# Graph attention: products ten steps behind the scores in place of eleven, and gathers that wait for half a ring slot

**Profiler page.** The page is one execution under the profiler, slowest core; times in us unless marked ns, Lnnn a source line. Parts: engine busy times, 40 slices in busy tenths (PEclk is TensorE's granted clock), DMA queues, the critical chain, the costliest instruction groups (busy, mean ns, idle before and its releaser), DMA issues. The chain is left out here.

```text
span 1342.0 us, 24483 instructions
## 1 busy us (share of the span) xinstructions
PE 1120.0 (83%) x5659; PEld 828.5 (62%) x5659; DVE 1084.7 (81%) x2307; ACT 835.7 (62%) x3252; POOL 819.8 (61%) x849
## 2 busy tenths in 40 slices
PE   6959799998788899887998888899866663999994
PEld 4527577776666677665776666677645552565652
DVE  7758999999899999997999999999984982053545
ACT  3421388898688879787898878888854321323230
POOL 5557277777777777777777777777634644022133
PEclk9979999999899999998999999999979665999997
DMA  7476378888788878887888778887812444336330
GB/s 198 144 227 178 99 204 220 224 217 209 199 218 222 217 202 214 208 215 204 212 219 218 210 201 222 215 210 207 216 56 72 132 142 155 93 98 180 98 86 16
DMA packets 167497, 237.47 MB, mean 177 GB/s; under 512 B 40112, under 2 KB 134017, under 8 KB 167406
## 3 DMA queue, kind: packets, MB, share of 16 engines
q1 hardware_dynamic: 123310, 130.22, 34.3%
q0 software_dynamic: 41216, 103.67, 30.4%
q10 hardware_dynamic: 2880, 2.66, 0.6%
HBM read 189.57 MB, written 48.91 MB: 178 GB/s over the span
## 5 line engine op out<-in xcount | busy, mean ns | idle before, releaser
L1507 ACT ACTIVATE e_prod<-gathered_rows,e_prod 128x64 f32<-128x64 f32 x2728 | 670.4, 334 | 5.7
L1078 POOL DMA_INDIRECT gathered_rows<-d_xl,e_idx x576 | 548.5, 952 | 187.8 <-issue 160.9
L1452 PE MATMUL bank<-e_prod,e_selt 128*128 128x260 f32 x1408 | 362.6, 403 | 46.8 <-ACT e_prod L1507 21.8
L1452 PEld LDWEIGHTS bank<-e_prod,e_selt 128*128 128x128 f32 x1408 | 269.2, 198 | 112.4 <-issue 47.2
L1398 PE MATMUL bank<-e_xr,e_sel 128*128 128x256 bf16 x2112 | 293.7, 276 | 12.4 <-DVE e_sel L1144 12.4
L1403 PE MATMUL bank<-gathered_rows,ident 128*128 128x256 f32 x704 | 221.8, 398 | 51.9 <-DMA gathered_rows<-d_xl,e_idx 49.2
L1398 PEld LDWEIGHTS bank<-e_xr,e_sel 128*128 128x128 bf16 x2112 | 206.4, 99 | 80.8 <-issue 18.0
L1169 DVE TENSOR_REDUCE e_score<-e_edge 128x16 f32<-128x1024 f32 x176 | 212.5, 1207 | 0.3
L1403 PEld LDWEIGHTS bank<-gathered_rows,ident 128*128 128x128 f32 x704 | 109.4, 196 | 66.6 <-DMA gathered_rows<-d_xl,e_idx 58.6
L1946 POOL DMA_INDIRECT out_dram<-f_out,f_index x32 | 45.2, 1414 | 160.0 <-DVE f_out L2061 155.2
L1152 DVE TENSOR_TENSOR e_edge<-bank,gathered_rows 128x512 f32<-128x512 f32 x176 | 118.8, 675 | 23.7 <-PE bank L1403 23.7
(11 more groups left out here) (315 smaller groups left out, 1092.3 us busy)
## 6 DMA issues: line engine op xcount, KB each, us to landing
e_xr<-d_xr SPq DMA_DIRECT2D x176, 192.0 KB
d_hist<-e_acc SPq DMA_DIRECT2D x176, 130.0 KB
e_drow<-d_rel SPq DMA_DIRECT2D x176, 128.0 KB
w_rows<-in_L_ffn_w_dram SPq DMA_DIRECT2D x16, 1024.0 KB, 7.2
gathered_rows<-d_xl,e_idx POOLq DMA_INDIRECT x576, 4.3
d_in<-lambda_w SPq DMA_DIRECT2D x18, 350.7 KB
e_rows<-d_rows SPq DMA_DIRECT2D x22, 192.5 KB
x_rows<-in_x_dram SPq DMA_DIRECT2D x8, 512.0 KB, 5.5
```

The costliest lines, as they stand in the source:

```text
L1078: pool.indirect_dma_start(xl[:, q.slot * G + g, :], None, m.d_xl, bass.IndirectOffsetOnAxis(ap=column, axis=0)).then_inc(gathered[q.slot], 16)
L1452: last = pe.matmul(ps_agg[b], selt[:, b, g, :], flat(prod[:, b, g, :, :]), start=(g == 0), stop=(g == G - 1))
L1507: last = act.activation(prod[:, b, g, h, 0:HEAD], xl[:, q.slot * G + g, h * HEAD:h * HEAD + HEAD], ACT.Copy, scale=prod[:, b, g, h, HEAD:H ...
```

**Old kernel.**

| What | Value |
| --- | --- |
| Median of 3 runs | 1346.47 us (1344.91 to 1346.56) |
| The profiled execution, its span | 1343.73 us, 1342.0 us |
| TensorE busy, weight loads | 1120.0 us (83%), 828.5 us |
| VectorE busy | 1084.7 us (81%) |
| ScalarE busy | 835.7 us (62%) |
| GpSimd busy | 819.8 us (61%) |
| TensorE, all edge matmuls of one quad at full clock (640.1 to 642.7 us) | 2.6 us |
| VectorE in a step that closes nothing | 4.2 us |

**Computes.**

```python
def gat(x, src, dst):                      # 2500 nodes, 80000 edges sorted by dst, 4 heads of 64
    xl = (x @ W_l).reshape(N, HEADS, HEAD_DIM)
    xr = (x @ W_r).reshape(N, HEADS, HEAD_DIM)
    e = xl[src] + xr[dst]
    e = jnp.where(e >= 0, e, NEG_SLOPE * e)
    score = jnp.einsum('ehd,hd->eh', e, att)
    m = jax.ops.segment_max(score, dst, num_segments=N)
    ex = jnp.exp(score - m[dst])
    denom = jax.ops.segment_sum(ex, dst, num_segments=N)
    alpha = ex / (denom[dst] + SM_EPS)
    agg = jax.ops.segment_sum(alpha[:, :, None] * xl[src], dst, num_segments=N)
    h = jax.nn.elu(agg.reshape(N, OUT_DIM) + bias) + x
    return layernorm(h) * gamma + beta
xn = _layernorm(x)
x = x + gat(xn, src, dst) + lambda_mix(xn)      # linear attention over the nodes
x = x + ffn(_layernorm(x))                      # top-1 of 8 experts, 256 -> 1024 -> 256, capacity 391
```

**Modification.**

`WEIGH_LAG` goes from `RUN + 3` = 11 to `RUN + 2` = 10 steps, and with it `CLOSE_LAG` (12 to 11) and `SPREAD_LAG` (10 to 9), that are counted from it. So quad 0 of a run is multiplied in step 2 of the next run, the step in which its `e_diff` is made, and summed in step 3. `factor`, `rescale` and `spread_factor`, which carry sums over from run to run, move forward with it. `prod` is now raised twice a quad, after groups 0 and 1 and after groups 2 and 3, and GpSimd waits for each half before it gathers into it, with one more `settle` (an increment of a semaphore) a quad. In the last quads, where `SHARED` = `QUADS - WEIGH_LAG` and ScalarE multiplies only half, there is one raise a quad as before.

```diff
--- before.py
+++ after.py
@@ -890,7 +890,7 @@
             middle_part(TILES - 1)
 
 
-WEIGH_LAG = RUN + 3
+WEIGH_LAG = RUN + 2
 CLOSE_LAG = WEIGH_LAG + 1
 SPREAD_LAG = WEIGH_LAG - 1
 STORE_LAG = CLOSE_LAG + 4
@@ -1069,10 +1069,11 @@
                     pool.wait_ge(s["idx"], q.run - 1)
                 if q.known() and q.k < EARLY:
                     return
-                if q.since(RING):
-                    pool.wait_ge(s["prod"], q.k - RING + 1)
-                settle(pool, m)
                 for g in range(G):
+                    if g % 2 == 0 and q.since(RING):
+                        pool.wait_ge(s["prod"], (q.k - RING) * 2 + g // 2 + 1)
+                    if g % 2 == 0:
+                        settle(pool, m)
                     at = q.at * G + g
                     column = m.idx[:, q.k * G + g:q.k * G + g + 1] if q.known() else idx[p][:, at:at + 1]
                     pool.indirect_dma_start(xl[:, q.slot * G + g, :], None, m.d_xl, bass.IndirectOffsetOnAxis(
@@ -1286,8 +1287,6 @@
                 at = q.at if closing else None
                 if at == 0:
                     linear(o)
-                if at == 3:
-                    factor(o)
                 if live:
                     sum_edges(q)
                 if at == 2:
@@ -1302,25 +1301,29 @@
                     take_ends(o)
                     chain_on(o)
                     carry(o)
-                if at == 4:
+                if at == 3:
                     rescale(o)
                 v = q.ago(WEIGH_LAG)
-                if v.known() and SHARED <= v.k < QUADS:
+                if v.known() and SHARED <= v.k < QUADS and at != 2:
                     share_weights(v)
                 w = q.ago(SPREAD_LAG)
-                if at == 4 and q.since(SPREAD_LAG) and w.exists():
+                if at == 3 and q.since(SPREAD_LAG) and w.exists():
                     spread(w)
                 if q.since(CLOSE_LAG):
                     add_sums(q.ago(CLOSE_LAG))
-                if at != 4 and q.since(SPREAD_LAG) and w.exists():
+                if at != 3 and q.since(SPREAD_LAG) and w.exists():
                     spread(w)
                 if at == 1:
                     first_gap(o)
                     first_drop(o)
                 if at == 2:
                     less_tops(o)
+                    if v.known() and SHARED <= v.k < QUADS:
+                        share_weights(v)
                 if live:
                     scores(q)
+                if at == 2:
+                    factor(o)
                 if at == 0:
                     scan_on(o)
                     scan_back(o)
@@ -1445,7 +1448,7 @@
                     pe.wait_ge(s["acc"], q.k - 1)
                 if q.known() and q.k == 0:
                     pe.wait_ge(sl["var"], 2)
-                pe.wait_ge(s["prod"], q.k + 1)
+                pe.wait_ge(s["prod"], q.k + 1 + SHARED if q.known() and q.k >= SHARED else q.k * 2 + 2)
                 if q.known() and q.k >= SHARED:
                     pe.wait_ge(s["shares"], q.k - SHARED + 1)
                 for g in range(G):
@@ -1506,7 +1509,8 @@
                     for h in range(HEADS):
                         last = act.activation(prod[:, b, g, h, 0:HEAD], xl[:, q.slot * G + g, h * HEAD:h * HEAD + HEAD], ACT.Copy,
                                               scale=prod[:, b, g, h, HEAD:HCOLS])
-                last.then_inc(s["prod"], 1)
+                    if g % 2 == 1:
+                        last.then_inc(s["prod"], 1)
 
             def next_sources(q):
```

**Effect.** Run time went up by 5.1%.

| | Before | After |
| --- | --- | --- |
| Median | 1346.61 us | 1416.35 us |
| Ratio after to before, 95% interval | | 1.0514 (1.05 to 1.0528) |
| Span of the profiled execution | 1342.0 us | 1414.5 us |
| First and last `e_diff` (22 of them) | 158.4, 995.5 us | 157.8, 1067.4 us |
| So one run of eight quads, on average | 39.86 us | 43.31 us |

The kernel is 70 us slower. Both kernels make their first `e_diff` at 158 us and need about 23 us from the last one to the last addition of sums, so the time is lost between them: 3.45 us in each of 21 runs is 72.5 us, the whole difference of the two spans.

What follows compares the result with a forecast made beforehand. GpSimd's 40.1 us a run bounded the kernel before; VectorE's 41.3 us would bound it after. 1.2 us times 20 runs is 24 us, less 4 us at the ends: about +20 us, 1366 us, range 1342 to 1395.

Steps and rivals of the forecast that it cites:

- the direction: Whole kernel: slower, chance 0.68, against faster 0.24 and within 0.2% 0.08; forecast about +20 us.
- GpSimd sets the pace before, and its ring is free: GpSimd's gathers from 163.7 us: back to back, 1.25 us each, 40.1 us a run, ring slots free long before wanted.
- the first gather on a released slot: Start of the gather stream at 163.7 us: release by halves and a step earlier starts it about 2 us earlier.
- A wait within one step pushes VectorE past GpSimd's pace: Run's closing: VectorE loses 3.4 us against 2.6 us of slack; its run becomes 41.3 us, above GpSimd's 40.1.
- The clock was left out of the sum: TensorE at the closing: idle some 5 us a run, might fall to 0.50 of its clock; named only as a further risk.
- The gain in the drain: End of the kernel: one product step of about 2 us goes.

**Why the direction was right and the size wrong.**

**The main cause.** With the lag of ten steps, TensorE's sums of a run's first quad stand ahead of the next quad's edges, in the very step in which that quad's products are still being made. TensorE, and behind it VectorE, wait for a chain that nothing overlaps, and the wait lets TensorE's clock fall. A run of eight quads takes 43.31 us in place of 39.86. With the products still made at ten steps, but the sums, the spread and the rescale back at their old steps, the kernel took 1340.5 us against 1343.4 for the kernel before on the same chip. So neither the earlier products nor the changed release of the ring costs anything; the place of the sums, moved together with the small operations around them, does.

**What the 70 us consist of.** With TensorE kept busy by matmuls whose result nobody uses, the clock stayed at 1.00 and the kernel took 1381.1 us; with the lag of ten alone it took 1416.6, on the same chip. So about half is the plain wait (37.7 us over the kernel before), and the other half the clock (35.5 us). These two kernels differ in the release by halves as well, which was worth 2.3 us at the old lag, so the split is good to a few microseconds. By the run of eight quads: 39.86 us before, 41.54 with the wait filled, 43.39 with the lag of ten alone.

**GpSimd sets the pace before, and its ring is free: right.** Before, gathers followed each other every 1.25 us and, after the first release, never waited for products. It set the pace on average, not in every run: 11 of the 21 intervals between two `e_diff` (score less maximum, made once a run) are 37.7 to 38.9 us, and three are 43 to 46 us. In the longest, from 593.9 to 639.6 us, TensorE waits 7.5 us for gathered rows. Releasing the ring by halves at the old lag took 1341.1 us against 1343.4. Counted from the first `e_diff`, the first gather on a released slot started after 3.4 us in place of 5.3, with that release alone and in the changed kernel too: 1.9 us earlier, where 2 us were forecast.

**A wait within one step pushes VectorE past GpSimd's pace: right, and near in size at full clock, in part by luck.** The prediction had VectorE idle for three microseconds until the sums were there, and its run at 41.3 us: 37.5 us of work, 3.4 us lost in the closing step, 0.4 us of small waits. With TensorE kept at work, VectorE idled 2.88 us at that place and a run took 41.54 us. The parts are less exact than their total. VectorE's 186.2 us of work in 200 (at 300 to 500 us of the kernel before) are 37.3 us in a run of 40.1, not 37.5, and the forecast's own times for the closing step give a loss of 3.3 us, not 3.4. Measured with the wait filled, VectorE works 38.2 us a run and idles 3.35. In the kernel before, a run from one `e_diff` at 274.2 us to the next at 312.1 took 37.9 us, 37.7 of them work, so VectorE had 2.2 us to lose and not 2.6. Too little work and too much idle time cancelled in part. In the changed kernel GpSimd waits up to 4.0 us for products, for which it had not waited after the first release before: the pace has passed from it to the closing chain.

**The clock was left out of the sum: this step failed.** The prediction saw TensorE idle for some 5 us a run and a fall of the clock after a stall of 5.8 us, and put it beside the sum as a further risk. It is the rule here. TensorE waits 3.44 us for `e_f`, has 0.55 us of work and waits 2.29 us for the products; the granted clock, 0.99 at 632 to 633 us, is 0.50 a microsecond later and stays so to 643 us. The sums then take 3.83 us in place of 1.99, and the next edges start late by as much. That stands right on VectorE's wait, which becomes 4.7 us in place of 2.9. The kernel before showed such a fall too, 0.50 at 630 to 633 us, behind a stall of 5.8 us for gathered rows. There gathers were late anyway, and the average run kept GpSimd's pace (39.86 us); in the changed kernel the fall stands on the chain that sets the pace, once in each run. The 1.8 us by which the sums lengthen, times 21 runs, are 39 us, and with them the forecast of 1366 would have been 1405, within 1% of the 1416 measured (an estimate). What is left are small terms: 0.24 us a run by which the run without the clock's fall was forecast too short, and as much by which the average run of before was shorter than the 40.1 us that the forecast took for all.

The Trainium skill, in "TensorE: Matmul & The Clock Gate", section "Loop structure matters more than you think", says that the loop nest decides whether matmuls run warm, and sets dense work on TensorE against long waits for DMA before every matmul, which let the clock fall to its lower level. Here the waits are for VectorE and ScalarE, and the trace agrees: the granted clock is 0.90 over 300 to 700 us with the wait left open and 1.00 with it filled.

**The gain in the drain: too large.** One product step of about 2 us was to go at the end. From the last `e_diff` to the start of the last addition of sums it is 23.1 us before (995.5 to 1018.6) and 22.5 us after (1067.4 to 1089.9), 0.6 us less.

**What to carry to other kernels.**

A lag in a software pipeline isn't just latency to be shortened: at a lag of ten the consumer of a chain across three engines stands directly behind it in TensorE's order, ahead of work that could have covered it. Before shortening a lag, write down for each in-order engine what it has to do between the producer's start and the consumer's turn; if that is less than the chain takes, the difference is paid in every round, unless all engines that follow have slack of that size.

Where the wait is TensorE's own and what follows it sets the pace, put that work into the sum at the lower clock, not beside it as a risk: here the clock doubled the loss. Matmuls whose result nobody uses can win that half back (1416.6 to 1381.1 us), though not the wait itself. And what is only early work (here the products) can be advanced alone while its consumer stays where it is.

**What the runs showed of the hardware.**

One small matmul in the middle of a wait didn't bring the clock back: it had fallen to 0.50 at 633 us, TensorE worked 0.55 us from 635.25 between waits of 3.44 and 2.29 us, and the granted clock stood at 0.50 on both sides of that work. It rose again only within 643 to 644 us, though TensorE had been busy since 638.1:

```profile
642.00:643.00 1.00, 1.00 (x6) 0.69 (x5) 0.91 (x2) 0.97 (x5) 0.88 (x1) 0.50 0.50 133
643.00:644.00 1.00, 1.00 (x8) 0.76 (x7) 1.00 (x2) 1.00 (x6) 0.82 (x1) 0.89 0.38 92
644.00:645.00 1.00, 1.00 (x8) 0.91 (x6) 0.47 (x2) 1.00 (x6) 0.70 (x2) 1.00 0.51 175
```

A second wait and a semaphore increment per quad on GpSimd, between indirect DMAs of 0.95 us each, were invisible: the idle time between two gathers stayed at 0.30 us.
